# Summing attention values over sequences with identity matmuls in the last two turns

**Trace summary.** The page is one execution under the profiler, slowest core; times in us unless marked ns, Lnnn a source line. Parts: engine busy times, 40 slices in busy tenths (PEclk is TensorE's granted clock), DMA queues, the critical chain, the costliest instruction groups (busy, mean ns, idle before and its releaser), DMA issues. The chain is left out here.

```text
span 576.4 us, 10437 instructions
## 1 busy us (share of the span) xinstructions
PE 431.8 (75%) x3106; PEld 400.3 (69%) x3106; DVE 427.6 (74%) x895; ACT 311.7 (54%) x758; POOL 334.1 (58%) x353
## 2 busy tenths in 40 slices
PE   4979999899967877799599565430422299999995
PEld 4979989897966876798588552320302199999995
DVE  6678767462848989978978989989569955556554
ACT  2446576656746565587487474361310176676651
POOL 3645743132859899887896897716209677740000
PEclk9979999999989978979979976555565599999999
DMA  4000250000000100100200200200371256765553
GB/s 149 28 27 28 75 163 1 2 1 1 1 1 1 37 2 1 37 1 2 73 1 1 73 2 0 73 0 0 105 206 43 85 156 191 211 203 163 163 167 91
DMA packets 37316, 36.96 MB, mean 64 GB/s; under 512 B 7228, under 2 KB 26844, under 8 KB 37132
## 3 DMA queue, kind: packets, MB, share of 16 engines
q1 hardware_dynamic: 35612, 32.82, 19.5%
q0 software_dynamic: 1504, 3.08, 2.1%
q10 hardware_dynamic: 144, 0.38, 0.2%
HBM read 27.00 MB, written 9.27 MB: 63 GB/s over the span
## 5 line engine op out<-in xcount | busy, mean ns | idle before, releaser
L1189 PE MATMUL scores_ps<-nT_all 128*128 128x128 f32 x576 | 77.2, 288 | 1.9 <-ACT expo L593 1.6
L1198 PE MATMUL pv_ps<-n_aug,expo 128*128 128x129 f32 x576 | 76.1, 283 | 1.9 <-ACT pv_sb L602 1.8
L1189 PEld LDWEIGHTS scores_ps<-nT_all 128*128 128x128 f32 x576 | 73.8, 204 | 4.0 <-ACT expo L593 1.8
L1198 PEld LDWEIGHTS pv_ps<-n_aug,expo 128*128 128x128 f32 x576 | 71.9, 200 | 2.9 <-issue 2.3
L469 POOL TENSOR_TENSOR pool_products<-queries_keys 128x1024 f32<-128x1024 f32 x24 | 56.2, 2366 | 12.8 <-ACT values L661 8.1
L1521 PE MATMUL y_ps<-w_now,hidden_T 128*128 128x128 f32 x432 | 59.5, 281 | 2.7 <-DVE y_bias L1713 2.3
L479 POOL TENSOR_TENSOR pool_products<-pool_probs,values 128x1024 f32<-128x1024 f32 x24 | 55.5, 2345 | 9.7 <-DVE pool_probs L973 9.7
L1511 PE MATMUL hT_ps<-xT_sorted,w_now 128*128 x432 | 58.6, 280 | 0.0
L1476 POOL DMA_INDIRECT h_all<-expert_rows,source x47 | 47.8, 1018 | 17.3 <-DMA h_all<-expert_rows,source 7.8
L593 ACT ACTIVATE expo<-scores_ps,shift_col 128x384 f32<-128x384 f32 x96 | 52.7, 575 | 8.2 <-PE scores_ps L1189 5.9
L1521 PEld LDWEIGHTS y_ps<-w_now,hidden_T 128*128 128x128 f32 x432 | 52.4, 191 | 6.1 <-issue 4.5
(11 more groups left out here) (225 smaller groups left out, 1092.2 us busy)
## 6 DMA issues: line engine op xcount, KB each, us to landing
w_now<-w SPq DMA_DIRECT2D x54, 256.0 KB, 3.3
expert_rows<-h_all SPq DMA_DIRECT2D x6, 512.0 KB, 4.6
out<-y SPq DMA_DIRECT2D x46, 64.0 KB
x_in<-xT SPq DMA_DIRECT2D x7, 375.0 KB, 3.0
h_rows<-h SPq DMA_DIRECT2D x5, 512.0 KB, 3.3
w_sb<-w SPq DMA_DIRECT2D x1, 2048.0 KB, 8.4
h_all<-expert_rows,source POOLq DMA_INDIRECT x47, 3.7
tokw_sb<-tok_w SPq DMA_DIRECT2D x3, 192.0 KB, 4.2
```

The costliest lines, as they stand in the source:

```text
L1189: last = pe.matmul(bank[:, m * P:(m + 1) * P], nT_all[:, l, at:at + P], nT_all[:, l, j * P:(j + 1) * P], start=True, stop=True)
L1198: last = pe.matmul(pv_ps[:, 0:D + 1], expo[l % 2][:, m, :], n_aug[:, l, m, :], start=(m == 0), stop=(m == POS - 1))
```

**Timings so far.**

| what | value |
|---|---|
| time, median of 3 (lowest to highest) | 576.91 us (574.13 to 577.52) |
| the profiled execution: its time, its span | 578.12 us, 576.4 us |
| PE / DVE / ACT / POOL busy over the span | 75% / 74% / 54% / 58% |
| 340 to 350 us: PE / DVE / POOL busy, PE clock | 4.79 / 8.14 / 8.68 us, 0.84 |
| 350 to 360 us | 6.89 / 9.59 / 7.05 us, 0.65 |
| 360 to 370 us | 4.11 / 9.93 / 8.31 us, 0.52 |
| 390 to 400 us | 0.37 / 9.69 / 8.43 us, 0.50 |
| 410 to 420 us | 3.62 / 3.56 / 1.47 us, 0.50 |
| one value product on GpSimd (L479), mean of 24 | 2.345 us |
| first matmul of the last stage | at 422.03 us |

**Task.**

```python
def _L1_attn_ref(emb, W, b):              # emb = layernorm(h), (8, 748, 128)
    scaling = (E / N_HEAD) ** (-0.5)
    ft = jnp.einsum('lbe,oe->lbo', emb, W) + b
    ...
    scores = jnp.einsum('bld,bmd->blm', q, k) * scaling
    mask = scores == 0
    scores = jnp.where(mask, -jnp.inf, scores)
    attn = jax.nn.softmax(scores, axis=-1)
    attn = jnp.where(mask, jnp.zeros((), attn.dtype), attn)
    out = jnp.einsum('blm,bmd->bld', attn, v)
    ...
h = h + _L1_attn_ref(_layernorm(h, axis=-1), L1_attn_W, L1_attn_b)
h = h + _L1_ffn_ref(_layernorm(h, axis=-1), ...)   # gate logits, argmax, expert, sort by expert
```

**Patch.** In turns 4 and 5 the own half's value products go to the space of `nT_all`, which is no longer used by then, and VectorE doesn't sum them. TensorE does it: for each pair of sequences, eight matmuls with the identity accumulate the eight terms in `t_ps`, as a new kind of turn ("v") of that bank, and the residual reads the sum there. The residual of turn 4 moves behind the scores of turn 5 on VectorE. The next transposes into `t_ps` wait for the residual that reads it. In turn 5 the moments, normalization, gate and routing take GpSimd's half (sequences 4 to 7) first, and the routing's parts are reordered around the pooled sums.

```diff
--- before.py
+++ after.py
@@ -265,7 +265,7 @@
 
             def parts3(i):
                 last = POS - 1
-                return [(last, GROUP_L[0]), (last + 1, GROUP_L[1])] if i == last else [(i, ALL_L)]
+                return [(last, GROUP_L[1]), (last + 1, GROUP_L[0])] if i == last else [(i, ALL_L)]
 
             def done3(i):
                 return parts3(i)[-1][0] + 1
@@ -300,7 +300,16 @@
                     t_order += [("g", i - 2, 0), ("g", i - 2, 1)]
                 if i + 1 < POS:
                     t_order += [("q", i + 1, 1)]
-            t_order += [("g", i, g) for i in (POS - 2, POS - 1) for g in range(2)]
+                if i == POS - 2:
+                    t_order += [("v", i, 0)]
+            t_order += [("g", POS - 2, 0), ("g", POS - 2, 1), ("v", POS - 1, 0)]
+            t_order += [("g", POS - 1, 1), ("g", POS - 1, 0)]
+
+            def copied(turn):
+                return sum(what[0] != "v" for what in t_order[:turn])
+
+            own_more = nT_all[:].rearrange("p s t -> p (s t)")[:, 0:OWN * SEQS * D].rearrange(
+                "p (l x) -> p l x", l=OWN)
 
             def gate_bank(k):
                 return s_ps[0] if k == POS else g_ps
@@ -752,10 +761,10 @@
                         gate_exp(*parts3(i)[0])
                         expert_rows(i, i, ALL_L)
                     n3_of(last, *parts3(last)[0])
-                    copy_t("g", last, 0)
+                    copy_t("g", last, 1)
                     gate_exp(*parts3(last)[0])
                     n3_of(last, *parts3(last)[1])
-                    copy_t("g", last, 1)
+                    copy_t("g", last, 0)
                     expert_rows(last, *parts3(last)[0])
                     gate_exp(*parts3(last)[1])
                     expert_rows(last, *parts3(last)[1])
@@ -921,7 +930,8 @@
                         row_moments(h1, stats1, moments1, ls).then_inc(m1_ready, 1)
 
                     def moments_h3(i, k, ls):
-                        dve.wait_ge(h3_own, i + 1)
+                        if ls.start == 0:
+                            dve.wait_ge(h3_own, i + 1)
                         if ls.stop > OWN:
                             dve.wait_ge(h3_pool, i + 1)
                         if i >= 1:
@@ -985,14 +995,19 @@
                         return hs_flat[:, 2 * n * D:(2 * n + 2) * D].rearrange("p (l x) -> p l x", l=2)
 
                     def own_values(i, n):
+                        late = i >= POS - 2
+                        into = own_more[:, 2 * n:2 * n + 2] if late else own[:]
+                        if late:
+                            dve.wait_ge(s_done, s_turn("n", POS - 1, SEQS - 1, 1) + 1)
                         for m in range(2):
                             dve.tensor_tensor(
-                                own[:, m, :].rearrange("p (h c m) -> p h c m", h=HEADS, m=SEQS),
+                                into[:, m, :].rearrange("p (h c m) -> p h c m", h=HEADS, m=SEQS),
                                 hs_ps[:, 2 * n + m].unsqueeze(2).broadcast_to([P, HEADS, HD, SEQS]),
                                 vT[i % 2][:].rearrange("p (h c) m -> p h c m", c=HD),
                                 ALU.mult).then_inc(own_valued, 1)
-                        dve.wait_ge(own_valued, 4 * i + 2 * (2 - n))
-                        order_b.link(value_sums(own_att(n), own[:]))
+                        if not late:
+                            dve.wait_ge(own_valued, 4 * i + 2 * (2 - n))
+                            order_b.link(value_sums(own_att(n), own[:]))
 
                     def pool_values(i, n):
                         dve.wait_ge(pool_made, 8 * i + 2 * n + 6)
@@ -1001,11 +1016,14 @@
 
                     def third_residual(i):
                         dve.wait_ge(h2_ready, 2 * i + 1)
+                        if i >= POS - 2:
+                            dve.wait_ge(t_done, t_turn("v", i, 0) + 1)
                         if i >= 2:
                             dve.wait_ge(h3_stored[i % 2], 16 * (i // 2))
                             dve.wait_ge(n3_ready, done3(i - 2))
                         dve.tensor_tensor(h3[i % 2][:, 0:OWN].rearrange("p l d -> p (l d)"),
-                                          h_all[:, i, 0:OWN].rearrange("p l d -> p (l d)"), hs_flat,
+                                          h_all[:, i, 0:OWN].rearrange("p l d -> p (l d)"),
+                                          t_ps[:] if i >= POS - 2 else hs_flat,
                                           ALU.add).then_inc(h3_own, 1)
                         dve.wait_ge(h3_own, i + 1)
 
@@ -1075,6 +1093,8 @@
                         elif i < last:
                             moments_h1(i + 1, 0)
                         own_scores(i, 1)
+                        if i == last:
+                            third_residual(i - 1)
                         if i == 0:
                             moments_h1(1, 0)
                         if i == last:
@@ -1092,20 +1112,25 @@
                             moments_h1(i + 1, 1)
                         softmax_out(i)
                         own_values(i, 1)
-                        if i >= 2:
-                            gated = i - 1 if i == last else i - 2
+                        gated = i - 1 if i == last else i - 2
+                        if i in (2, 3):
                             route(gated, *parts3(gated)[0])
                         own_values(i, 0)
-                        if i >= 2:
+                        if i >= last - 1:
+                            route(gated, *parts3(gated)[0])
+                        if i in (2, 3):
                             route_weight(gated, *parts3(gated)[0])
-                        third_residual(i)
-                        if i == last:
-                            moments_h3(i, *parts3(i)[0])
+                        if i < last - 1:
+                            third_residual(i)
                         if i + 2 < POS:
                             sums(i + 2, 0)
                         pool_values(i, 0)
+                        if i >= last - 1:
+                            route_weight(gated, *parts3(gated)[0])
                         pool_values(i, 1)
                     last_residual(last)
+                    moments_h3(last, *parts3(last)[0])
+                    third_residual(last)
                     moments_h3(last, *parts3(last)[1])
                     for k, ls in parts3(last):
                         route(last, k, ls)
@@ -1207,14 +1232,16 @@
                     def transpose_4(src, *what):
                         turn = t_turn(*what)
                         if turn >= 1:
-                            pe.wait_ge(t_copied, turn)
+                            pe.wait_ge(t_copied, copied(turn))
+                            if t_order[turn - 1][0] == "v":
+                                pe.wait_ge(h3_own, t_order[turn - 1][1] + 1)
                         for m in range(OWN):
                             last = pe.transpose(t_ps[:, m * P:(m + 1) * P], src[:, OWN * what[2] + m, :],
                                                 ident[:])
                         last.then_inc(t_done, 1)
 
                     def project(i, g):
-                        pe.wait_ge(t_copied, t_turn("q", i, g) + 1)
+                        pe.wait_ge(t_copied, copied(t_turn("q", i, g) + 1))
                         if g == 0:
                             if i >= 1:
                                 pe.wait_ge(own_scored, 2 * i)
@@ -1244,15 +1271,27 @@
                         transpose_4(nw, "q", i, g)
 
                     def transpose_n3(i, g):
-                        parts = parts3(i)
-                        pe.wait_ge(n3_ready, parts[min(g, len(parts) - 1)][0] + 1)
+                        k = [k for k, ls in parts3(i) if ls.start <= OWN * g < ls.stop][0]
+                        pe.wait_ge(n3_ready, k + 1)
                         transpose_4(n3, "g", i, g)
+
+                    def sum_values(i):
+                        turn = t_turn("v", i, 0)
+                        pe.wait_ge(t_copied, copied(turn))
+                        for n in (1, 0):
+                            pe.wait_ge(own_valued, 4 * i + 2 * (2 - n))
+                            by_m = own_more[:, 2 * n:2 * n + 2].rearrange("p l (x m) -> p l x m", m=SEQS)
+                            for m in range(SEQS):
+                                last = pe.matmul(t_ps[:, 2 * n * D:2 * (n + 1) * D].rearrange(
+                                    "p (l x) -> p l x", l=2), ident[:], by_m[:, :, :, m],
+                                    start=(m == 0), stop=(m == SEQS - 1))
+                        last.then_inc(t_done, 1)
 
                     def gate(i, k, ls):
                         bank = gate_bank(k)
                         if k >= 1:
                             pe.wait_ge(lg_done, k if k < POS else k - 1)
-                        pe.wait_ge(t_copied, t_turn("g", i, 0 if ls.stop == OWN else 1) + 1)
```

(7 more changed lines are left out.)

**Predicted.** VectorE bounds the last two turns' attention from 340 us, a four-engine chain the end behind 387 us; 3.6 lost less 0.5 won is +3.1 us, a full clock may return 1: 579.0 us, range 575.0 to 583.0.

**Outcome.** New time over old: 1.0144, so slower.

| | before | changed |
|---|---|---|
| time, median (lowest to highest) | 577.21 us (574.13 to 577.79), 4 runs | 585.03 us (583.11 to 587.25), 4 runs |
| ratio to before | 1 | 1.0144, 95% interval 1.0098 to 1.0189 |
| the profiled execution: its time, its span | 578.12 us, 576.4 us | 583.11 us, 581.4 us |
| A: turn 4's softmax sums begin (VectorE) | 344.66 us | 341.05 us |
| B: turn 5's softmax sums begin (VectorE) | 387.16 us | 390.99 us |

The change costs 1.44%, about 8.3 us (5.7 to 10.9 us by the interval). The change touches nothing up to A, so distances from A, not absolute times, are to be compared; why A lies 3.6 us earlier in this one execution is not shown. The stretch from A to B is 7.44 us longer, and the one from B to C hardly moves.

The account below looks back on a forecast made before the run.

Parts of the forecast that it names:

- The bank serializes turn 3's gate behind turn 4's residual: Turn 3's transposes and gate start only at 369.2 us, when the shared bank is free, and end at 376.6 us.
- the 3.6 us that the prediction had for turn 4: VectorE's routing of turn 3 waits for the gate and begins 3.6 us later; the 4.4 us won become a stall.
- The duration of the sums: TensorE's 16 products of 256 columns take 0.73 us each, 11.6 us in all, or 6 at the full clock.
- The sum of +3.1 us: Whole change: 3.6 us lost at turn 3's routing less 0.5 us won in the last turn.
- The last turn: First normalization starts 17.5 us behind the exponential's end, before 18.0: 0.5 us won, with TensorE's sums hidden.
- The strongest way to the other side: Full clock shrinks the gate's chain from 7.3 to about 4.5 us, both final chains by about 1 us each: 575 us.

**Why the prediction was wrong.**

**The main cause.** The change took reductions off VectorE in turn 4 and put in their place, ahead of turn 3's transposes and gate, a chain that VectorE then waits for: the sums on TensorE, VectorE's residual that frees the shared bank, and only then transposes and gate. VectorE waited 3.44 us for the sums and 7.23 us for the gate. With turn 4 alone changed the kernel took 584.39 us against 576.20; with turn 4 put back, the stretch between the softmax sums of turns 4 and 5 was 42.50 us again, as before, and not 49.94.

**The bank serializes turn 3's gate behind turn 4's residual: right.** The prediction said that the transposes could start only behind the residual, and that the won time would turn into a stall at the routing. It did: VectorE waited 7.23 us there. With turn 4's sums moved to a free bank, and nothing else changed, the wait was 3.81 us and the kernel took 580.97 us; with the sums also read from neighbours, for which VectorE writes in another order, the wait was gone and the kernel as fast as before (576.27 us beside 576.38). With the read alone changed (one run, 581.22 us), the stretch between the two softmax sums was 4.2 us longer than before, near the 3.6 us that the prediction had for turn 4.

**The duration of the sums: the step that failed.** The prediction scaled a matmul's 1.09 us for 384 neighbouring columns down to 0.73 us for 256 and said 6 to 11.6 us for 16, ending at or before the moment at which VectorE asks for them. They took 14.88 us, 0.93 us each at either clock, and VectorE waited 3.44 us. The row that it was scaled from reads neighbours; the new matmuls read every eighth float, 32 bytes apart. With only the read changed to neighbours the same 16 took 7.07 us and that wait was gone. The row was no clean basis for another reason too: TensorE's clock rose from 0.50 to full in the middle of it (at about 357.0 us), while the three products of the same kind before it, at half clock, took 1.48 us each. But turn 4's sums ran at the full clock, and 7.07 us for neighbours lies within 6 to 11.6, so this doesn't explain the miss. The Trainium skill (SBUF — State Buffer, Specifications (TRN2)) says that SBUF, where the products lie, has lines of 16 bytes, that full bandwidth needs at least two hits in a line, and that each crossing to a new line pays a penalty. By that rule every float of the step of 32 bytes pays, and the trace agrees: 0.93 us against 0.44. Only these two steps ran, so that the lines of memory are the reason is not shown by the runs.

**The size.** Predicted was that turn 3's routing starts 3.6 us later than before; measured from turn 4's softmax sums it was 7.4 us later. Of the missing 3.8 us, 3.44 are the wait for the sums and 0.5 are VectorE's later arrival (its scores end 24.4 us behind the softmax sums, not 23.8), less 0.1 to 0.2 of a slightly shorter gate chain. The sum of +3.1 us became about +8.3: the time was 585.03 us, above the upper end of the range at 583.0. From turn 4's softmax sums to the last stage the trace holds 7.35 us of it. The last stage, which the change doesn't touch, was 1.3 us longer in the profiled execution, as TensorE reached its full clock about 2.5 us later in it; whether the change causes that is open.

**The last turn: the gain was mis-sized, and its end is luck.** The prediction had the first normalization start 17.5 us behind the exponential's end instead of 18.0, a gain of 0.5 us with the sums hidden. It started 17.9 us behind it, so only 0.1 us was there to win: with the sums read from neighbours they were hidden, and from turn 5's softmax sums to the last stage it took 34.74 us against 34.87 before. In the changed kernel they were not hidden: they held the transposes up by 1.4 us, and the full clock behind them happened to pay that back (34.78 us). With only the last turn changed the clock fell earlier, this stretch took 1.05 us more than before, and the kernel took 578.96 us against 576.38. Of that 0.56% (0.31% to 0.81%) the profile shows this 1.05 us and 1.0 us in the last stage, where TensorE reached its full clock about 2.5 us later than before; why it did is open.

**The strongest way to the other side: half of it happened.** The prediction's way to a faster kernel was that the sums keep TensorE at its full clock and the gate's chain shrinks from 7.3 to about 4.5 us. TensorE was at its full clock through all of turn 4's sums, but it didn't last through the gate: the first four transposes took 0.74 us, the next 1.09 and the gate 3.56 us, as before. When the transposes came right behind the sums, in both kernels with turn 4's sums in a bank of their own, they and the gate took 4.7 us in all.

**What to carry to other kernels.**

Before work is moved to an engine that looks idle, write down what that engine has to do next for the engine that is relieved: here TensorE was idle, but a gate that VectorE needed stood behind the new work. A buffer shared by an ordered list of turns makes each new turn a wait for its reader; look for a bank that is free by then. Take a matmul's duration only from a row with the same step of its moving operand, and check on both sides what a layout costs, as a step that is taken from the reader goes to the writer.

**What the runs showed of the hardware.**

- A float32 matmul with 256 moving columns took 0.93 us when they lay 32 bytes apart, at the half clock and at the full one nearly alike (14.88 us for 16 at the full clock, 15.10 with nearly 5 us of them at half), and 0.44 us at the full clock when they were neighbours (7.07 us for 16). Neighbours do follow the clock: with their first 5 us at half, the 16 took 9.61 us.
- A VectorE product of 1,024 floats per partition took 1.93 us when written with a step of 512 bytes, against 1.22 us in a row.
- The 16 sums took 7.07 us while VectorE and GpSimd both worked on SBUF. The Trainium skill (SBUF — State Buffer, Who interferes with whom) says that TensorE never waits on another engine there; the trace shows nothing against it.
- TensorE's clock was at full speed through all of turn 4's sums in the changed kernel. They ended at 368.68 us, TensorE waited 1.02 us, and the clock fell in the transposes that followed (0.54 from 370 to 371 us, then 0.50): four took 0.74 us and the next four, 0.78 us later, 1.09 us.
- The last stage is the same code in all eight kernels, yet its profile was 154.3 to 154.5 us long in the four where TensorE's first whole microsecond at the full clock came 41 us behind the stage's first matmul, and 155.4 to 155.8 us in the four where it came 44 us behind.
